# Count matrix of a four-layer graph network: banks emptied in pairs, one wide one-hot in eight made by GpSimd

## The diff under test

ScalarE now empties bucket 0 alone and then the buckets in pairs (1 and 2, 3 and 4, ...): one copy of two banks and one clearing of two banks, after the last hit of the second bucket. The row of ends is cut to every other entry for it. In each batch VectorE makes the wide one-hots of the first seven hits, and GpSimd that of the eighth. TensorE waits for a count of each. GpSimd's other work of the stage moves between its one-hots: it reads four blocks ahead of the first one, the other blocks one at a time at the start of a block, and spreads the indirect writes and the casts over the blocks.

```diff
@@ -480,6 +480,7 @@
         at_chunk, at_group = (part(wide2, HITS // 2 * k, HITS // 2).bitcast(i16) for k in range(2))
         opened = part(wide2, HITS, HITS).bitcast(i32)
         ends_row = part(wide2, 2 * HITS + 512, BUCKETS).bitcast(i32)[0:1, :]
+        even_ends = part(wide2, 2 * HITS + 512 + BUCKETS, BUCKETS // 2 + 1).bitcast(i32)[0:1, :]
         steps = part(arena, 0, GROUPS * P // 2).bitcast(bf16)[0:SPAN, :].rearrange("p (g m) -> p g m", g=GROUPS)
         compares = [part(arena, 1024 + THIRD // 2 * k, THIRD // 2).bitcast(bf16)[0:SPAN, :] for k in range(3)]
         pair_cmp = part(arena, 3840, 512).bitcast(bf16)[0:TILES, 0:PAIRS + SLOTS]
@@ -613,6 +614,7 @@
 
         run([("sync", lambda e, _: e.dma_start(ends_row, hit_ends.rearrange("d g -> (d g)").unsqueeze(0)), 16),
              ("vector", lambda e, _: e.memset(ends_row[:, BUCKETS - 1:BUCKETS], HITS + AHEAD), 1),
+             ("vector", lambda e, _: e.tensor_copy(even_ends, ends_row[:, 0:BUCKETS:2]), 1),
              ("vector", lambda e, _: e.tensor_copy(psum[:, 7, 0:P + 1], iota[:, :]), 1),
              ("sync", weights_loaded, 1)])
 
@@ -844,7 +846,7 @@
             s_head = [sem(f"s_head{k}") for k in range(4)]
             s_cols, s_used, s_ready, s_turn, s_turned = sem("s_cols"), sem("s_used"), sem("s_ready"), sem("s_turn"), sem("s_turned")
             s_pick, s_found, s_rows, s_one = sem("s_picks"), sem("s_found"), sem("s_rows"), sem("s_one")
-            s_staged, s_clear = sem("s_staged"), sem("s_clear")
+            s_staged, s_clear, s_pool_ready = sem("s_staged"), sem("s_clear"), sem("s_pool_ready")
             s_look_mark, s_chunk_mark = sem("s_look_mark"), sem("s_chunk_mark")
             s_stored = [sem(f"s_stored{k}") for k in range(BANKS)]
             stored = [16 + 16 * len([n for n in range(BUCKETS) if (n + 1) % BANKS == k]) for k in range(BANKS)]
@@ -895,17 +897,29 @@
                             e.wait_ge(s_cols, n // 3 + 1)
                             e.tensor_scalar(src_i[:, at], src_i[:, at].bitcast(fp32), -1.0, 0.0, op0=ALU.add, op1=ALU.max)
 
-                    for m in range(CHUNK_BLOCKS):
-                        if m >= 4:
-                            e.wait_ge(s_turn, m - 3)
+                    def read(m):
                         for k in range(pieces):
                             at = m * P + k * PIECE
                             e.dma_start(head[:, at:at + PIECE, :], bucketed_v[:, at:at + PIECE, D:D + 3]).then_inc(s_head[m % 4], 16)
+
+                    for m in range(4):
+                        read(m)
                     e.wait_ge(s_marks, 64)
-                    for n in range(2 * TILES):
-                        mark(n)
-                    for n in range(12):
-                        columns(n)
+                    e.wait_ge(s_one, 1)
+                    for b in range(BLOCKS):
+                        if b and b + 3 < CHUNK_BLOCKS:
+                            e.wait_ge(s_turn, b)
+                            read(b + 3)
+                        e.wait_ge(s_rows, b + 1)
+                        for n, at in enumerate(range(b * P, (b + 1) * P, BATCHED)):
+                            k = at + BATCHED - 1
+                            e.wait_ge(s_used, at + BATCHED)
+                            e.tensor_scalar(hot_key[:, k % AHEAD, :], from_one[:, 0:GROUP * P], key_of[:, k:k + 1],
+                                            None, op0=ALU.is_equal).then_inc(s_pool_ready, 1)
+                            if b and n % 2 == 1 and 6 * (b - 1) + n // 2 < 2 * TILES and n // 2 < 6:
+                                mark(6 * (b - 1) + n // 2)
+                            if b >= BLOCKS - 6 and n in (12, 14):
+                                columns(2 * (b - BLOCKS + 6) + (n - 12) // 2)
                     e.wait_ge(s_look_mark, 16 * TILES)
                     e.wait_ge(s_chunk_mark, 16 * TILES)
 
@@ -934,7 +948,7 @@
                                 e.tensor_tensor(hot_src[at // BATCHED % batches_ahead],
                                                 row_of[:, at:at + BATCHED].rearrange("p (c k) -> p c k", k=2).unsqueeze(2).broadcast_to([P, BATCHED // 2, P, 2]),
                                                 pair_no.unsqueeze(1).broadcast_to([P, BATCHED // 2, P, 2]), ALU.is_equal)
-                                for k in range(at, at + BATCHED):
+                                for k in range(at, at + BATCHED - 1):
                                     e.tensor_scalar(hot_key[:, k % AHEAD, :], from_one[:, 0:GROUP * P], key_of[:, k:k + 1],
                                                     None, op0=ALU.is_equal).then_inc(s_ready, 1)
 
@@ -989,7 +1003,9 @@
                                 at = i * RUN + k
                                 if k % BANKS == 0:
                                     e.wait_ge(s_clear, at_least_zero(bucket[k + BANKS - 1]))
-                                    e.wait_ge(s_ready, at + BANKS)
+                                    e.wait_ge(s_ready, at - at // BATCHED + BANKS - at % BATCHED // BANKS)
+                                    if at % BATCHED:
+                                        e.wait_ge(s_pool_ready, at // BATCHED + 1)
                                 e.matmul(flat[:, ds((bucket[k] & (BANKS - 1)) * 512, 512)],
                                          lhsT=hot_src[at // BATCHED % batches_ahead][:, at % BATCHED // 2, :, at % 2], rhs=hot_key[:, at % AHEAD, :],
                                          start=False, stop=True, skip_group_check=True).then_inc(s_used, 1)
@@ -1007,17 +1023,21 @@
 
                 @block.scalar
                 def _(e):
-                    for b in range(BUCKETS):
-                        k, g = (b + 1) % BANKS, b % GROUPS
-                        if g in (0, 7):
+                    for j in range(BUCKETS // 2 + 1):
+                        if j % 8 == 0:
+                            n_ends = min(8, BUCKETS // 2 + 1 - j)
                             _, end = nc.values_load_multi_w_load_instructions(
-                                ends_row[:, b:b + (7, GROUPS - 7)[g == 7]], engines=(ENG.Activation,), min_val=1, max_val=HITS + AHEAD,
+                                even_ends[:, j:j + n_ends], engines=(ENG.Activation,), min_val=1, max_val=HITS + AHEAD,
                                 skip_runtime_bounds_check_because=reason)
-                        e.wait_ge(s_stored[k], 16 * (b // BANKS) + 16)
-                        e.wait_ge(s_used, at_least_zero(end[g % 7]))
-                        e.copy(stage[:, k, :], psum[:, k, :]).then_inc(s_staged, 1)
-                        e.wait_ge(s_staged, b + 1)
-                        e.copy(psum[:, k, :], blank[:, :]).then_inc(s_clear, 1)
+                        buckets = [b for b in (2 * j - 1, 2 * j) if b >= 0]
+                        for b in buckets:
+                            e.wait_ge(s_stored[(b + 1) % BANKS], 16 * (b // BANKS) + 16)
+                        e.wait_ge(s_used, at_least_zero(end[j % 8]))
+                        k = (buckets[0] + 1) % BANKS
+                        banks = slice(k, k + len(buckets))
+                        e.copy(stage[:, banks, :], psum[:, banks, :]).then_inc(s_staged, len(buckets))
+                        e.wait_ge(s_staged, 2 * j + 1)
+                        e.copy(psum[:, banks, :], blank[:, :].unsqueeze(1).broadcast_to([P, len(buckets), 512])).then_inc(s_clear, len(buckets))
 
             return (Baton(s_turn, CHUNK_BLOCKS), Baton(s_turned, CHUNK_BLOCKS), Baton(s_found, BLOCKS),
                     [Baton(s_stored[k], stored[k]) for k in range(BANKS)])
```

## What the kernel has to compute

```python
edge_index = jnp.stack([src, dst])
h = jnp.maximum(_layernorm(x, axis=-1), 0.0)
x = x + _L0_gnn_ref(h, edge_index, ...)      # agg = segment_sum(x[src], dst)
h = jnp.maximum(_layernorm(x, axis=-1), 0.0)
x = x + _L1_gnn_ref(h, edge_index, ...)      # attention over the edges of each dst
h = jnp.maximum(_layernorm(x, axis=-1), 0.0)
x = x + _L2_gnn_ref(h, edge_index, ...)      # three means over the edges of each dst
h = jnp.maximum(_layernorm(x, axis=-1), 0.0)
x = x + _L3_gnn_ref(h, edge_index, ...)      # an MLP on each edge, then a mean by dst
```

## Where the time went without the edit

| what | value |
|---|---|
| median of 3 runs | 7929.53 us (7927.18 to 7931.61) |
| profiled execution | 7936.03 us |
| its span | 7934.3 us |
| hits on TensorE (L993), first and last start | 2327.8 us, 3286.9 us |
| busy in 2327 to 3290: PE, DVE, ACT, POOL | 671.7, 860.0, 715.4, 251.4 us |
| DVE L938, 2304 one-hots of 512 | 671.7 us |
| ACT L1018 and L1020, 637 each | 370.3 and 375.6 us |
| granted TensorE clock in 2327 to 3290 | 0.93 |

### One profiled run, no edit

How to read it: one execution, slowest core, us unless ns; L and a number is a source line. 1 busy time by engine, 2 the same in 40 slices (tenths; PEclk the granted TensorE clock), 3 DMA queues, 4 the chain that set the end, 5 groups by cost and what they waited for, 6 DMA issues and landing times. The chain is left out here.

```text
span 7934.3 us, 125951 instructions
## 1 busy us (share of the span) xinstructions
PE 5757.7 (73%) x34171; PEld 3893.1 (49%) x34171; DVE 5795.9 (73%) x14393; ACT 2885.3 (36%) x6377; POOL 2816.0 (35%) x2821
## 2 busy tenths in 40 slices
PE   4777777787756676677730388858999977777779
PEld 4455555555532222222220277754445566666669
DVE  6888888888869898776669899982112267777779
ACT  0222222222237788445420188850000023333322
POOL 0577777777751260000000000000000066666655
PEclk9666666656569999899965699979999999999989
DMA  3233333333347666499949566636777777777777
GB/s 111 86 103 103 103 103 103 103 103 103 103 93 174 170 179 179 141 359 416 350 193 422 230 215 214 213 104 231 240 256 251 237 188 196 200 200 197 200 152 230
DMA packets 1025358, 1498.35 MB, mean 189 GB/s; under 512 B 110297, under 2 KB 701678, under 8 KB 1011260
## 3 DMA queue, kind: packets, MB, share of 16 engines
q1 hardware_dynamic: 764484, 1183.12, 45.9%
q0 software_dynamic: 85536, 167.71, 8.1%
q10 hardware_dynamic: 174682, 139.54, 6.3%
HBM read 1070.80 MB, written 419.13 MB: 188 GB/s over the span
## 5 line engine op out<-in xcount | busy, mean ns | idle before, releaser
L798 POOL DMA_INDIRECT bucketed<-arena,wide x1563 | 1544.5, 988 | 728.6 <-issue 712.8
L2258 PE MATMUL psum<-wide,arena 128*128 x4160 | 807.8, 335 | 308.7 <-DVE arena L2309 303.7
L2171 POOL DMA_INDIRECT arena<-table,src_i x832 | 816.6, 982 | 461.0 <-PE psum L2272 284.4
L2258 PEld LDWEIGHTS psum<-wide,arena 128*128 128x128 f32 x4160 | 655.9, 206 | 449.8 <-issue 386.4
L993 PE MATMUL psum<-arena 128*128 128x512 bf16 x2304 | 654.4, 413 | 290.7 <-DVE arena L938 218.0
L2099 POOL DMA_DIRECT2D table<-wide x13 | 9.6, 737 | 2405.5 <-DVE wide L1998 2405.5
L686 PE MATMUL psum<-w_edge,arena 128*128 128x256 f32 x1568 | 855.9, 645 | 0.0
L2309 DVE TENSOR_SCALAR arena<-wide,tile_first 128x128 f32 x2080 | 535.4, 305 | 305.2 <-ACT psum L2210 154.3
L1749 PE MATMUL psum<-sums,arena 128*128 128x129 f32 x4802 | 602.6, 281 | 156.5 <-DVE arena L1739 156.5
L691 PE MATMUL psum<-arena 128*128 128x49 bf16 x1568 | 353.5, 225 | 456.6 <-ACT wide L715 389.7
L938 DVE TENSOR_SCALAR arena<-sums 128x512 bf16<-128x512 int16 x2304 | 671.7, 367 | 0.0
(11 more groups left out here) (499 smaller groups left out, 12213.0 us busy)
## 6 DMA issues: line engine op xcount, KB each, us to landing
arena<-halved SPq DMA_DIRECT2D x441, 384.0 KB, 3.8
arena<-adjacency SPq DMA_DIRECT2D x98, 1568.0 KB, 7.8
adjacency<-wide SPq DMA_DIRECT2D x588, 256.0 KB
arena<-adjacency SPq DMA_DIRECT2D x196, 640.0 KB, 3.9
arena<-adjacency SPq DMA_DIRECT2D x111, 768.0 KB, 7.9
halved<-arena SPq DMA_DIRECT2D x147, 384.0 KB, 7.8
wide<-bucketed ACTq DMA_DIRECT2D x208, 256.0 KB
arena<-bucketed SPq DMA_DIRECT2D x416, 128.0 KB
```

The costliest lines, as they stand in the source:

```text
L798: e.indirect_dma_start(bucketed, bass.IndirectOffsetOnAxis(ap=places[k][0:size, c:c + 1], axis=0), rows[k][0:size, c, :], None).then_inc(s ...
L2171: e.indirect_dma_start(ring[:, k, c, :], None, table, bass.IndirectOffsetOnAxis(ap=src_i[:, chunk:chunk + 1], axis=0)).then_inc(s_got[k], 16)
L2258: e.matmul(flat[:, ds((chunk & 3) * 512 + 2048, P)], lhsT=hot[:, i % 8, :], rhs=table_in[:, ds(tile * P, P)], start=False, stop=True, skip ...
```

## Measured

The kernel now needs 2.1% more time.

The changed kernel takes 8095.39 us (median of 4 runs, 8088.11 to 8099.33), the kernel before 7929.67 us (median of 4). The ratio is 1.0208, with a 95% interval from 1.0192 to 1.0224. So it is 165.7 us slower. The profiled execution's span is 8097.1 us, 162.8 us more than before.

A forecast was written before the change was run, and what follows sets the result against it. The prediction took VectorE to bound the build. Its terms were -79 (relief), -45 (pairs), +158 (GpSimd's price) and +38 (first wait), summing to +72 us, so 8000 us, with a range of 7885 to 8100 us.

The forecast's parts named there:

- The sign of the pairs: ScalarE's emptying in the build: pairs shorten its share, which is not the bound, and take away waits, estimated at 45 us.
- The price of a one-hot on GpSimd: GpSimd's arithmetic holds VectorE up in the build: 0.55 us for each 512-element one-hot, 158 us for 288.
- that discount: GpSimd's one-hot: some 0.6 us lost per instruction on 416 elements, but 0.55 us estimated for 512, as these are 16 bit wide.
- What this price does to the time: GpSimd's 288 one-hots holding up VectorE, the bound of the build, were entered as +158 us in the kernel's time.
- The relief of VectorE: The change takes 288 wide one-hots of 0.273 us each off VectorE in the build, so 79 us go.
- The wait of the first batch: GpSimd issues sixteen reads before its first one-hot, so TensorE stands some 38 us in the first batch, never given back.
- the terms add up: Whole build: the four terms were summed, -79 - 45 + 158 + 38 = +72 us.
- the prediction said slower: Whole kernel: 72 us slower, with a chance of 0.64 for slower by over 0.2%.
- The fear that GpSimd's own work would bound the blocks with reads: In blocks that still read, GpSimd's one-hots, writes and reads come to about a block's length, so it may bound there.

## Afterwards

### Why the prediction was wrong

**The sign of the pairs was wrong; this is the step that failed.** The prediction said that pairs shorten ScalarE's work, which is not the bound, and so take away about 45 us of waits. With the pairs alone the kernel took 8081.9 us against 7931.5: they cost 150.4 us. This is the main cause of the measured 165.7 us. The prediction counted ScalarE's busy time, which did fall (746 to 646 us for copies and clearings), and did not ask when each bank comes free. There are four banks, and a bucket has 3.6 hits on average. Before, a bank was free as soon as 1.2 us after its own last hit, and in that time TensorE worked in the other banks. With pairs, the first bank waits until its neighbour is complete, and both are then held for another 2.1 us, while TensorE has only the two banks of the other pair. So with the pairs alone TensorE's waits for a cleared bank rose from 54.5 to 135.9 us, and since the buffer of one-hots was full meanwhile, VectorE, the bound of the stage, waited 179.0 us for TensorE where it had waited 58.8. What shows that the release is the cause: with ScalarE's instructions left single, but both banks given free together after the pair's end, the kernel took 8074.98 us, 144.5 us above before; the same instructions in the same order, each bank given free by its own clearing, cost 79.1 us; and with the first bank copied and cleared before the second (free 1.2 us after the pair's end, 0.9 us sooner than with the pairs) 57.7 us were left. How much of this acts by TensorE's clock stays open: with the pairs alone its hits took 694.2 us at a granted clock of 0.88 in the stage, where they had taken 654.4 at 0.93.

**The price of a one-hot on GpSimd had the right sign and was too small.** The prediction estimated 0.55 us of VectorE's time for each of 288, 158 us in all. With VectorE making every one-hot and GpSimd an extra eighth of each batch that nobody reads, VectorE's 2304 took 890.6 us, where they took 679.7 with the same program of GpSimd less these one-hots, so 0.73 us for each. The changed kernel shows the same: 2016 one-hots at the rate of before (671.7 us for 2304) would be 588 us; they took 795.8, so 0.72 us for each, 208 us in all. The estimate came from a stretch of the trace of before in which GpSimd ran twelve instructions on 416 elements without a pause. VectorE's lines there are these; usual are 2.19 us for eight wide one-hots (x8) and 0.68 for the narrow one:

```profile
2918.87 1.30 DVE L934 TENSOR_TENSOR arena<-sums 128x1024 bf16<-128x1024 bf16 x1 [0.76 <-PE psum L993]
2920.10 5.16 DVE L938 TENSOR_SCALAR arena<-sums 128x512 bf16<-128x512 int16 x8
...
2925.78 4.22 DVE L938 TENSOR_SCALAR arena<-sums 128x512 bf16<-128x512 int16 x8
2929.93 1.38 DVE L934 TENSOR_TENSOR arena<-sums 128x1024 bf16<-128x1024 bf16 x1
2931.23 4.17 DVE L938 TENSOR_SCALAR arena<-sums 128x512 bf16<-128x512 int16 x8
...
2935.92 2.73 DVE L938 TENSOR_SCALAR arena<-sums 128x512 bf16<-128x512 int16 x8
```

The wide ones lost 7.5 us, 0.63 for each of GpSimd's twelve, which is the prediction's 0.6; with the two narrow ones it is 8.8 us, 0.74 for each. The prediction then went down to 0.55 because the new one-hot is 16 bit wide, and the runs do not bear that discount out.

**What this price does to the time was forecast too large.** The prediction's terms for GpSimd (79 us of relief, 158 of price, 38 of first wait) come to 117 us slower. GpSimd's one-hots and moved work without the pairs cost 49.3 us: of VectorE's lost time a part went into waits that it had anyway. Those for TensorE to use up one-hots were 58.8 us before, and only one of 23.2 us, in the first batch, was left. Against the kernel with the moved work alone, which was 18.8 us faster than before, the one-hots cost 68 us.

**The relief of VectorE was about right.** 79 us were forecast for 288 one-hots fewer; at the mean rate of before, 671.7 us for 2304, they are 84 us. No run shows this term by itself.

**The wait of the first batch was right in kind and nearly in size.** 38 us were forecast from the sixteen reads ahead of GpSimd's first one-hot; TensorE stood for 31.3 us.

**That the terms add up was wrong.** GpSimd's one-hots with the moves, without the pairs, cost 49.3 us, and the pairs alone 150.4; together they cost 165.7 and not 200. From first to last hit, the stage lasts 1113 us with the pairs alone and 1144.5 with the whole change; the 31 us between them are as much as the first wait, though no run shows that they are it. VectorE was busy 869 us of the stage with the pairs alone and 989 with the whole change, 120 us more, and of these 89 went into time in which it had stood: its wait for TensorE to use up one-hots fell from 179.0 to 118.8 us, 23 of them new, in the first batch. So it was in part luck that the prediction said slower: it said so for GpSimd's price, which the pairs mostly hide, and had the sign wrong of the term that sets the time. It forecast 72 us, and 165.7 were measured.

The fear that GpSimd's own work would bound the blocks with reads did not come true: after the first batch GpSimd was the last to be waited for by less than 4 us in all, and it waited 268.8 us for TensorE itself.

The Trainium skill, "Perfetto Trace Analysis", section "Optimizing Scalar/DVE Operations", says that larger operations help when the engine is saturated, and that where ScalarE is not saturated but causes bubbles on others, smaller instructions may let work end sooner. The trace agrees: ScalarE was busy 715 of 963 us, so not saturated, and merging its instructions cost 150.4 us. But smaller instructions alone bring nothing: single ones that give both banks free together cost 144.5 us.

### What to carry to other kernels

An engine that empties a ring of buffers is judged by when it gives each buffer free, not by how busy it is: merging two evictions saved 100 us of ScalarE's work and cost 150 us of time; with four banks a pair is half of the ring, and no other number of banks was tried. Before moving work from VectorE to GpSimd, look for a stretch where GpSimd already computes beside it and read what all of VectorE's instructions lose there; then ask how much of that falls on waits that VectorE has anyway. And when two costs fall on the same waits, run each alone: the trace of both together showed neither at its size.

### What the runs showed of the hardware

- A one-hot of 512 columns from 16-bit to 16-bit took GpSimd 1.94 us (mean) where VectorE has one every 0.27 us, and took some 0.72 to 0.77 us from VectorE for each, so about 2.7 times what it spared.
- ScalarE's copy of two PSUM banks took 1.01 us and of one 0.58 us; the clearing 1.02 and 0.59 us. Run back to back, though, single copies start some 0.49 us apart (two end after 1.07 us), so that copy, copy, clear, clear over single banks takes 2.1 us, the same as the two wide instructions. There was little to win by merging.
- In the stage TensorE's granted clock was 0.93 before and 0.85 after, both between the levels of 1.2 and 2.4 GHz; it stood more between short runs of hits, and its busy time for the same work rose from 671 to 731 us. Its hits lie on the way from one clearing to the next, so this can be a part of the cost; no run separates it from the waits.
- The stage began 11 us earlier with GpSimd's moved program and 17 us earlier in the changed kernel, though the code ahead of it is the same. The difference arises ahead of the stage: GpSimd's last indirect write there started at 2287.3 us before, 2275.6 with the moved program and 2269.7 in the changed kernel. What makes this was not tried.
